# A scan layer on eight cores: one activation for x_proj's result, third buffers, and a new order of all engines

## The chip, the cores and the metric

One Trainium2 chip, all 8 NeuronCores. Every core runs the same program on its own image of the batch of 8; nothing is exchanged between cores. The metric is the device time of the slowest core in microseconds. Each core has a matmul engine (TensorE, PE in the profile), a vector engine (VectorE, DVE), an activation engine (ScalarE, ACT), GpSimd (POOL) and SyncE (SP), which here only issues DMAs. Every engine works through its own list of instructions in order; they meet through semaphores alone.

## The reference

Layer 0 makes, for one image of 128 channels and 128x128 pixels, four dilated convolutions, queries, keys and values, and a linear attention; layer 1 is a Mamba block over the 16384 pixels as one sequence. The part that matters here, with 256 inner channels and 16 states:

```python
xz = x @ W_in
xh, z = jnp.split(xz, 2, axis=-1)
xh = jax.nn.silu(_causal_conv_k2(xh, conv_w, conv_b))
x_dbl = xh @ W_x                      # 8 columns for dt, 16 of B, 16 of C
dt = jax.nn.softplus(dt_low @ W_dt + b_dt)
A = -jnp.exp(A_log)
...
dA = jnp.exp(dt_t[..., None] * A)
dBx = dt_t[..., None] * B_t[:, None, :] * x_t[..., None]
h = dA * h + dBx
y = jnp.einsum('bdn,bn->bd', h, C_t)
...
y = y * jax.nn.silu(z)
return y @ W_out
```

After it come a group norm over the whole image, a silu and a residual.

## The kernel before, in words

`phase_a` is layer 0; it leaves the attention's 17 rows `un_dram` and a folded input weight `w_xz`. `phase_c` is the group norm, the silu and the residual. The change is in `phase_b`, the Mamba block, which takes some three quarters of the time.

**Tiling.** The sequence is cut into 32 chunks (NCH) of 512 pixels (CH). The 256 inner channels lie on 128 partitions as two halves. For each of the 16 states, one scan per half (`run_scan`, line 1112, on VectorE) computes h = d_a*h + dbx over the chunk, starting at the last column of the chunk before.

**Stages of one chunk.** TensorE makes xh (`inner`, line 919) and z (`gated`, line 927) from `un`, two halves each, into the two banks of `p_ps`. ScalarE takes silu of each (`silu_x` line 759 to `xc`, `silu_z` line 767 to `zs`). TensorE makes x_proj (`project_x`, line 938): 64 rows of one bank, 0 to 31 the low rows of dt, 32 to 63 the rows of B and C. ScalarE moves them to `low_bc` in two activations: `rows` (line 783, rows 32 to 63) and `low` (line 776, rows 0 to 31, with a bias that sets row 0 to one). The B and C rows go to `bc_dram` (`store_bc`) and come back spread over all partitions: B by groups of four states (`load_b`, `b_all`, 3 slots), C by groups of two (`load_c`, `c_all`, 3 slots). `turn_bc` (line 948) turns the rows for `copy_bct`; `project_dt` (line 958) and `softplus` (line 800) make dt; GpSimd multiplies dt and xc (`make_dtx`, line 710); `copy_dtx` (line 808) puts dtx into PSUM for VectorE.

**States.** A state's decays exp(dt*A) come from ScalarE (`decay`, line 816) into `d_a`, two slots, so ScalarE is at most two scans ahead. Its product dtx*B is made on VectorE for the states of `ON_DVE` (line 1091) and on GpSimd for those of `ON_POOL` (line 686, 4 slots of `dbx_p`). A slot is written again only when the scan of the state that used it is done: the states of `ON_POOL` take the four slots in turn, and the first four of a chunk wait for the last users of the chunk before:

```python
def slot_user_before(states, i, slots):
    return (i - slots, 0) if i >= slots else (max(k for k in range(len(states)) if k % slots == i % slots), 1)
```

The sum over states gathers in `y_ps` in two ways. For the states of `WEIGHED`, GpSimd multiplies h by C (`weigh_out`, line 700, 4 slots of `hc`) and TensorE adds it (`add_state`, line 976). For those of `TURNED`, TensorE transposes h (`turn`, line 989, two parts, one for each bank of `p_ps`), ScalarE copies it with C as its scale (`weigh_turned`, line 832, 2 slots), and TensorE turns it back into the sum (`add_turned`, line 1001). D's skip opens the sum (`add_skip`, line 967). When all 16 states are in, VectorE gates with `zs` (`gate`, line 1122), TensorE makes the output (`out_product`, line 1013), ScalarE copies it (`copy_out`, line 842), SP stores it and VectorE takes its statistics.

**Order.** Nothing is planned at run time: the lists at the end of each engine's block are written out by hand, one iteration per chunk, and run across chunks. ScalarE's iteration km holds the silu and softplus of chunk km+1; TensorE's holds `inner`, `gated` and `project_x` of chunk km+2 at its end; GpSimd's last lines work for chunk km+1 already. `after(eng, name, runs)` waits until a stage has run so often. In the list of TensorE a call names the semaphores that free its bank.

Of the kernel before, what the change touches and what calls it, by code (L numbers as in the profile page):

```python
# [483 lines left out]
def phase_b(nc, t, w_xz, h, b_all, un_dram, gmat_dram, o_dram, bc_dram, moments):  # L484
# [6 lines left out]
    with ExitStack() as ctx:  # L491
# [9 lines left out]
        one_row = sb("one_row", [32, 1])  # L501
# [8 lines left out]
        xc = sb("xc", [128, 2, 2, CH])  # L510
        zs = sb("zs", [128, 2, 2, CH])
# [35 lines left out]
        wx_mm, low_done, rows_done, bc_stored = stage("wx_mm"), stage("low_done"), stage("rows_done"), stage("bc_stored")  # L547
# [33 lines left out]
        def _(sp):  # L581
# [9 lines left out]
            def load_b(km, g):  # L591
                if not 0 <= km < NCH:
                    return
                at = NB * km + g

                after(sp, "dbxp_done", products_through(ON_POOL, at - BSLOTS))
                after(sp, "dbxv_done", products_through(ON_DVE, at - BSLOTS))
                sp.dma_start(b_all[:, at % BSLOTS], bc_dram[km % 2, CG * g:CG * g + CG].partition_broadcast(128)
                             ).then_inc(b_in[at % BSLOTS], 16)

            def load_c(km, g):
                if not 0 <= km < NCH:
# [5 lines left out]
                             bc_dram[km % 2, S + CW * g:S + CW * g + wide].partition_broadcast(128)  # L608
                             ).then_inc(c_in[at % CSLOTS], 16)

            def store_bc(km):
                if not 0 <= km < NCH:
                    return
                after(sp, "rows_done", km + 1)
                sp.dma_start(bc_dram[km % 2], low_bc[32:64]).then_inc(bc_stored, 16)
# [54 lines left out]
        def _(pool):  # L670
# [33 lines left out]
            def make_dtx(km):  # L704
# [5 lines left out]
                nc.gpsimd.tensor_tensor(dtx[:, km % 2], dt[:, km % 2], xc[:, km % 2], ALU.mult).then_inc(dtx_done, 1)  # L710

            for km in range(-1, NCH):
                weigh_out(km, 1)
                weigh(km, 7)
                weigh_out(km, 2)
                weigh(km, 8)
                weigh_out(km, 3)
                weigh(km, 9)
                weigh_out(km, 5)
                weigh(km, 10)  # L720
                weigh_out(km, 6)
# [10 lines left out]
                weigh_out(km, 13)  # L732
# [6 lines left out]
        def _(act):  # L739
# [11 lines left out]
            def silu_x(km, half):  # L751
                if not 0 <= km < NCH:
                    return
                if half == 0:
                    nc.scalar.preload_act_table_set("silu_and_others")
                after(act, "skip_mm", km - 1)
                after(act, "dtx_done", km - 1)
# [12 lines left out]

            def low(km):
# [4 lines left out]
                nc.scalar.activation(low_bc[0:32], p_ps[0:32, 1], ACT.Identity, bias=one_row[:]).then_inc(low_done, 1)  # L776

            def rows(km):
                if not 0 <= km < NCH:
                    return  # L780
                after(act, "wx_mm", km + 1)
                after(act, "bc_stored", 16 * km)
                nc.scalar.activation(low_bc[32:64], p_ps[32:64, 1], ACT.Copy).then_inc(rows_done, 1)

            def copy_bct(km):
# [3 lines left out]
                nc.scalar.activation(c_t[:, km % 2], p_ps[:, 1, 0:SUB * 2 * S].rearrange("t (j n) -> t j n", j=SUB)[:, :, S + WS:],  # L789
                                     ACT.Copy).then_inc(bct_done, 1)  # L790

            def softplus(km):
                if not 0 <= km < NCH:
                    return
                nc.scalar.preload_act_table_set("softplus")
# [4 lines left out]
                nc.scalar.activation(dt[:, km % 2], p_ps[:], ACT.Softplus).then_inc(dt_done, 1)  # L800
                nc.scalar.preload_act_table_set("exp_and_others")
# [8 lines left out]
            def decay(km, n, half):  # L810
# [4 lines left out]
                after(act, "scan", 2 * S * km + 2 * n + half - 1)  # L815
                nc.scalar.activation(d_a[:, half], dt[:, km % 2, half], ACT.Exp,  # L816
                                     scale=a_neg[:, half, n:n + 1]).then_inc(a_done, 1)

            def weigh_turned(km, n, i):
# [11 lines left out]
                for j in (0, 1):  # L831
                    last = nc.scalar.activation(hct[:, run % TURN_SLOTS, 2 * i + j], p_ps[:, 1 - i, 256 * j:256 * j + 256],  # L832
# [3 lines left out]
            def copy_out(km):  # L836
# [5 lines left out]
                nc.scalar.activation(o_sb[:], p_ps[:, 1], ACT.Copy).then_inc(o_copied, 1)  # L842

            after(act, "consts", 4)
            for km in range(-1, NCH + 1):
                decay(km, 1, 0)
                decay(km, 1, 1)
                weigh_turned(km - 1, 15, 0)
                decay(km, 2, 0)
                weigh_turned(km - 1, 15, 1)  # L850
                decay(km, 2, 1)
                decay(km, 3, 0)
                decay(km, 3, 1)
# [10 lines left out]
                copy_bct(km + 1)
                decay(km, 5, 1)
                softplus(km + 1)
                decay(km, 6, 0)
                decay(km, 6, 1)
                copy_out(km - 1)
                decay(km, 7, 0)  # L870
                decay(km, 7, 1)
                weigh_turned(km, 0, 0)
# [483 lines left out]
```

## Time and profile before

| what | value |
|---|---|
| median of 3 runs | 2018.1 us (2017.36 to 2019.51) |
| profiled execution, its own time | 2017.59 us |
| its span on the slowest core, core 5 | 2015.8 us (cores 2007.6 to 2015.8) |
| PE busy | 1849.8 us, 92% of the span |
| DVE busy | 1554.7 us, 77% |
| ACT busy | 1508.2 us, 75% |
| POOL busy | 1504.3 us, 75% |
| first and last gate of phase B | 426.7 and 1908.5 us |

The shares are averages over three phases. In phase B alone, from 400 to 1850 us, each of the four engines is busy for 91 to 99% of the time. The mean granted clock is 0.965 to 0.968 on every core, and 1.00 in that stretch. A timeline row gives the start, the length from the first start to the last end of the instructions merged into it, the engine, line and operation, the tiles and shapes, how many, and, in brackets, how long the engine had been idle and what released it. Instructions of one engine overlap a little, so a length is somewhat more than the distance to the next start.

### The profile page before, as it was taken

What the parts mean: (1) busy time and instruction counts of PE and PEld (TensorE: products, weight loads), DVE (VectorE), ACT (ScalarE), POOL (GpSimd) and SP (SyncE); (2) the same over time, 40 slices, a digit from 0 to 9 for tenths busy, and PEclk for the clock granted to TensorE, in tenths of its full rate; (3) what the DMA queues carried; (4) which work ended last, traced back from release to release, by engine and by line L of the source; (5) the groups of instructions that cost most, each with busy time, mean ns of one, the idle gap of its engine ahead of it and who ended that gap; (6) DMA issues with size and microseconds to landing.
All of it is one profiled execution on the core that took longest, in us unless ns stands there. A gap on an engine that the chain in (4) does not pass through costs nothing. (4 is left out here: it accounts for less than half of the span.)

```text
span 2015.8 us, 30758 instructions; the slowest of 8 cores (2007.6 to 2015.8 us)
## 1 busy us (share of the span) xinstructions
PE 1849.8 (92%) x10279; PEld 1126.7 (56%) x10279; DVE 1554.7 (77%) x1525; ACT 1508.2 (75%) x2671; POOL 1504.3 (75%) x663
## 2 busy tenths in 40 slices
PE   6999993599999999999999999999999999999806
PEld 2444341266666666666666666666666666666502
DVE  1112122699999999999999999999999999999704
ACT  1223232699999999999999999998999999999503
POOL 2000000799999999999999999999999999999700
PEclk9999996699999999999999999999999999999957
DMA  7000011534444444444444444443444444444137
GB/s 188 5 5 5 4 25 33 170 129 134 144 152 147 135 134 136 145 152 139 134 135 144 139 149 144 145 134 134 134 135 152 146 145 135 134 137 145 45 99 255
DMA packets 56385, 246.85 MB, mean 122 GB/s; under 512 B 7814, under 2 KB 12821, under 8 KB 36774
## 3 DMA queue, kind: packets, MB, share of 16 engines
q1 hardware_dynamic: 53012, 235.32, 36.9%
q10 hardware_dynamic: 3218, 9.57, 1.3%
q8 instruction: 84, 1.38, 0.3%
q14 instruction: 71, 0.58, 0.1%
HBM read 223.72 MB, written 21.15 MB: 121 GB/s over the span
## 5 line engine op out<-in xcount | busy, mean ns | idle before, releaser
L686 POOL TENSOR_TENSOR dbx_p<-dtx,b_all 128x1024 f32<-128x1024 f32 x352 | 828.4, 2362 | 48.0 <-DVE h L1112 46.0
L1112 DVE TENSOR_TENSOR_SCAN h<-d_a,h,dbx_p 128x512 f32<-128x512 f32 x682 | 827.2, 1264 | 1.7 <-issue 0.4
L816 ACT ACTIVATE d_a<-dt,a_neg 128x512 f32<-128x512 f32 x1024 | 706.9, 695 | 143.3 <-DVE h L1112 141.8
L700 POOL TENSOR_TENSOR hc<-h,c_all 128x1024 f32<-128x1024 f32 x256 | 602.5, 2360 | 9.5 <-DVE h L1112 6.7
L1001 PE MATMUL y_ps<-ident,hct 128*128 128x128 f32 x4096 | 501.3, 276 | 10.7 <-ACT hct L832 10.7
L976 PE MATMUL y_ps<-hc,ident 128*128 128x512 f32 x1024 | 487.9, 599 | 0.0
L1001 PEld LDWEIGHTS y_ps<-ident,hct 128*128 128x128 f32 x4096 | 477.3, 192 | 15.7 <-issue 15.7
L832 ACT ACTIVATE hct<-p_ps,c_t 128x256 f32<-128x256 f32 x1024 | 419.0, 472 | 2.3 <-PE p_ps L989 2.3
L1112 DVE TENSOR_TENSOR_SCAN h<-d_a,h,dbx_v 128x512 f32<-128x512 f32 x310 | 379.0, 1264 | 24.0 <-ACT d_a L816 23.9
L989 PEld LDWEIGHTS p_ps<-ident,h 128*128 128x128 f32 x2048 | 238.9, 141 | 116.7 <-issue 76.5
L989 PE MATMUL p_ps<-ident,h 128*128 128x128 f32 x2048 | 289.0, 274 | 5.0 <-ACT hct L832 3.5
L976 PEld LDWEIGHTS y_ps<-hc,ident 128*128 128x128 f32 x1024 | 176.9, 190 | 184.5 <-issue 161.7
L671 POOL MEMSET ident<- 128x128 f32 x1 | 0.2, 209 | 317.3 <-POOLq L54 317.3
L295 PE MATMUL conv_ps<-image,w_taps 128*32 128x512 f32 x1440 | 222.6, 595 | 0.0
L1091 DVE TENSOR_TENSOR dbx_v<-dtx_ps,b_all 128x1024 f32<-128x1024 f32 x160 | 188.3, 1210 | 14.9 <-ACT dtx_ps L808 14.9
L392 DVE RECIPROCAL k_inv<-k_nrm 128x4 f32<-128x4 f32 x32 | 5.7, 178 | 231.3 <-ACT k_nrm L244 231.3
L295 PEld LDWEIGHTS conv_ps<-image,w_taps 128*32 128x32 f32 x1440 | 63.6, 109 | 127.6 <-issue 126.9
L919 PE MATMUL p_ps<-un,w_xz 49*128 49x512 f32 x128 | 66.9, 645 | 47.0 <-DMA un<-un_dram 47.0
L255 ACT ACTIVATE s_sb<-s_ps 1x512 f32<-1x512 f32 x32 | 18.8, 587 | 117.8 <-PE s_ps L309 117.8
L710 POOL TENSOR_TENSOR dtx<-dt,xc 128x1024 f32<-128x1024 f32 x32 | 75.6, 2364 | 23.0 <-ACT dt L800 23.0
L1122 DVE TENSOR_TENSOR y<-y_ps,zs 128x1024 f32<-128x1024 f32 x32 | 39.2, 1224 | 41.0 <-PE y_ps L976 41.0
L927 PE MATMUL p_ps<-un,w_xz 49*128 49x512 f32 x128 | 66.7, 642 | 0.2 <-ACT xc L759 0.2
(128 smaller groups left out, 1349.1 us busy)
## 6 DMA issues: line engine op xcount, KB each, us to landing
b_all<-bc_dram SPq DMA_DIRECT2D x128, 1024.0 KB, 5.8
c_all<-bc_dram SPq DMA_DIRECT2D x128, 512.0 KB, 7.8
image<-in_x SPq DMA_DIRECT2D x4, 2048.0 KB, 18.6
o_dram<-o_sb SPq DMA_DIRECT2D x32, 256.0 KB, 7.6
h<-o_dram SPq DMA_DIRECT2D x8, 1024.0 KB, 11.5
out<-r_t ACTq DMA_DIRECT2D x8, 1024.0 KB, 6.6
un<-un_dram SPq DMA_DIRECT2D x64, 34.0 KB
bc_dram<-low_bc SPq DMA_DIRECT2D x32, 64.0 KB, 1.6
```

Source lines behind the costliest of these rows:

```text
L295: return nc.tensor.matmul(conv_ps[BR * (i + 1):BR * (i + 2), p], w_taps[:, i, n, :], image[:, y1:y1 + ROWS, x1:x1 + W], start=False, stop= ...
L686: nc.gpsimd.tensor_tensor(dbx_p[:, i % POOL_SLOTS], dtx[:, km % 2], b_all[:, at % BSLOTS, n % CG].unsqueeze(1).broadcast_to([128, 2, CH]), ...
L700: nc.gpsimd.tensor_tensor(hc[:, run % HC], h[:, n], c_all[:, at % CSLOTS, i % CW].unsqueeze(1).broadcast_to([128, 2, CH]), ALU.mult).then_ ...
L710: nc.gpsimd.tensor_tensor(dtx[:, km % 2], dt[:, km % 2], xc[:, km % 2], ALU.mult).then_inc(dtx_done, 1)
L816: nc.scalar.activation(d_a[:, half], dt[:, km % 2, half], ACT.Exp, scale=a_neg[:, half, n:n + 1]).then_inc(a_done, 1)
L832: last = nc.scalar.activation(hct[:, run % TURN_SLOTS, 2 * i + j], p_ps[:, 1 - i, 256 * j:256 * j + 256], ACT.Identity, scale=c_t[:, km % ...
L919: nc.tensor.matmul(p_ps[:, 1 - half], w_xz[:, 128 * half:128 * half + 128], un[:, p], start=True, stop=True).then_inc(xh_mm[half], 1)
L976: last = nc.tensor.matmul(y_ps[:, half], ident[:], hc[:, run % HC, half], start=False, stop=(n == Y_ORDER[-1]))
L989: last = nc.tensor.transpose(p_ps[:, 1 - i, 256 * j + 128 * half:256 * j + 128 * half + 128], h[:, n, half, c0:c0 + 128], ident[:])
L1001: last = nc.tensor.matmul(y_ps[:, half, 128 * j:128 * j + 128], hct[:, (NT * km + ti) % TURN_SLOTS, j, 128 * half:128 * half + 128], ident ...
L1091: nc.vector.tensor_tensor(dbx_v[:, i % DVE_SLOTS], dtx_ps[:], b_all[:, at % BSLOTS, n % CG].unsqueeze(1).broadcast_to([128, 2, CH]), ALU.m ...
L1112: nc.vector.tensor_tensor_scan(h[:, n, half], d_a[:, half], dbx, zero_col[:] if km == 0 else h[:, n, half, CH - 1:CH], ALU.mult, ALU.add). ...
```

## The change

It does seven things.

- `rows` and `low` become one activation on 64 rows (`low`), with a bias column of 64 rows; `rows_done` goes, and SP's store and `turn_bc` wait for `low_done`.
- `xc` and `zs` have three buffers for two; `bc_dram` has a slot for each chunk instead of two.
- The table loads of ScalarE leave the functions and stand in its list, still four in an iteration, now also where the functions return at once.
- Banks and the count of `d_a` and `p_ps` get names, with the values that they had.
- VectorE makes the products of states 5, 6, 9, 12, 15 instead of 4, 5, 6, 11, 14; turned are 0, 6, 7, 10, 12, 13, 14, 15 instead of 0, 4, 7, 8, 11, 12, 14, 15.
- The lists of all five engines are laid anew.
- SP stores the output ahead of the second B load, and makes the second C load after the fourth B load.

```diff
-ON_DVE = [4, 5, 6, 11, 14]
+ON_DVE = [5, 6, 9, 12, 15]
-TURNED = [0, 4, 7, 8, 11, 12, 14, 15]
+TURNED = [0, 6, 7, 10, 12, 13, 14, 15]
-Y_ORDER = [1, 2, 3, 0, 5, 4, 6, 7, 8, 9, 11, 12, 10, 14, 15, 13]
+Y_ORDER = [1, 2, 3, 4, 5, 0, 6, 7, 10, 8, 12, 13, 9, 14, 15, 11]
+DA, PB, XB, ZB = 2, 2, 3, 3
+INNER_BANK, GATED_BANK, DT_BANK, TURN_BANK = (1, 0), (1, 0), (0, 1), (1, 0)
+X_BANK, TBC_BANK, OUT_BANK = 1, 1, 1
...
             def low(km):
                 if not 0 <= km < NCH:
                     return
                 after(act, "wx_mm", km + 1)
                 after(act, "dt_mm1", km)
-                nc.scalar.activation(low_bc[0:32], p_ps[0:32, 1], ACT.Identity, bias=one_row[:]).then_inc(low_done, 1)
-
-            def rows(km):
-                if not 0 <= km < NCH:
-                    return
-                after(act, "wx_mm", km + 1)
                 after(act, "bc_stored", 16 * km)
-                nc.scalar.activation(low_bc[32:64], p_ps[32:64, 1], ACT.Copy).then_inc(rows_done, 1)
+                after(act, "bct_mm", km)
+                nc.scalar.activation(low_bc[:], p_ps[0:64, X_BANK], ACT.Identity, bias=one_row[:]).then_inc(low_done, 1)
```

SP's list, per iteration:

```diff
                 store_bc(km + 1)
                 load_c(km, 3)
                 load_b(km + 1, 0)
+                store_o(km - 1)
                 load_b(km + 1, 1)
                 load_b(km + 1, 2)
                 load_c(km + 1, 0)
-                load_c(km + 1, 1)
                 load_un(km + 2)
                 load_b(km + 1, 3)
-                store_o(km - 1)
+                load_c(km + 1, 1)
                 load_c(km + 1, 2)
```

GpSimd's list after the change (before: out 1, product 7, out 2, 8, out 3, 9, out 5, 10, out 6, 12, 13, out 9, 15, dtx, out 10, 0 to 3 of the next chunk, out 13):

```python
weigh_out(km, 1)
weigh_out(km, 2)
weigh(km, 7)
weigh(km, 8)
weigh_out(km, 3)
weigh(km, 10)
weigh(km, 11)
weigh_out(km, 4)
weigh_out(km, 5)
weigh_out(km, 8)
weigh(km, 13)
make_dtx(km + 1)
weigh(km, 14)
weigh(km + 1, 0)
weigh(km + 1, 1)
weigh(km + 1, 2)
weigh(km + 1, 3)
weigh_out(km, 9)
weigh(km + 1, 4)
weigh_out(km, 11)
```

VectorE's list up to state 12 after the change (before: statistics between 3a and 3b, then the gate, products 4 and 5, 4a to 5b, products 6 and 11, 6a to 7b, product 14); the rest is scans in order:

```python
run_scan(km, 3, 1)
run_scan(km, 4, 0)
weigh(km, 5)
gate(km - 1)
run_scan(km, 4, 1)
weigh(km, 6)
statistics(km - 2)
run_scan(km, 5, 0)
...
run_scan(km, 7, 0)
weigh(km, 9)
weigh(km, 12)
run_scan(km, 7, 1)
...
run_scan(km, 12, 0)
weigh(km, 15)
run_scan(km, 12, 1)
```

ScalarE's list after the change, up to state 8 (before: both parts of 15 weighed after 1b and 2a; silu of x, the copy of dtx and silu of z between 4a and 4b; `rows` and `low` between 4b and 5a; `copy_bct` between 5a and 5b; softplus between 5b and 6a; `copy_out` after 6b):

```python
decay(km, 1, 0)
weigh_turned(km - 1, 14, 0)
decay(km, 1, 1)
weigh_turned(km - 1, 14, 1)
decay(km, 2, 0)
decay(km, 2, 1)
weigh_turned(km - 1, 15, 0)
decay(km, 3, 0)
weigh_turned(km - 1, 15, 1)
decay(km, 3, 1)
decay(km, 4, 0)
copy_dtx(km)
decay(km, 4, 1)
decay(km, 5, 0)
nc.scalar.preload_act_table_set("silu_and_others")
silu_x(km + 1, 0)
silu_x(km + 1, 1)
silu_z(km + 1, 0)
silu_z(km + 1, 1)
nc.scalar.preload_act_table_set("exp_and_others")
decay(km, 5, 1)
low(km + 1)
decay(km, 6, 0)
decay(km, 6, 1)
copy_bct(km + 1)
decay(km, 7, 0)
decay(km, 7, 1)
nc.scalar.preload_act_table_set("softplus")
softplus(km + 1)
nc.scalar.preload_act_table_set("exp_and_others")
decay(km, 8, 0)
decay(km, 8, 1)
copy_out(km - 1)
```

Behind it the weighed parts stand between the decays: 0 after 9b and 10a, 6 after 11a and 11b, 7 both after 12a, 10 both after 13a, 12 after 14a and 14b, 13 after 15b and 0a of the next chunk.

TensorE's list after the change, from the middle of an iteration to its end (before, at the end: `turn` 15 part 0, `add_state` 10, `turn` 15 part 1, `add_turned` 14 and 15, both halves of `inner`, `add_state` 13, `gated`, `project_x`):

```python
add_turned(km, 10)
turn(km, 13, 0, ("turned0", NT * km + 5))
add_state(km, 8)
turn(km, 13, 1, ("turned1", NT * km + 5))
add_turned(km, 12)
turn(km, 14, 0, ("turned0", NT * km + 6))
turn(km, 14, 1, ("turned1", NT * km + 6))
add_turned(km, 13)
turn(km, 15, 0, ("turned0", NT * km + 7))
add_state(km, 9)
turn(km, 15, 1, ("turned1", NT * km + 7))
add_turned(km, 14)
add_turned(km, 15)
inner(km + 2, 0, ("dt_done", 1) if km == -1 else ("turned0", NT * km + 8))
add_state(km, 11)
inner(km + 2, 1, ("dt_done", 1) if km == -1 else ("turned1", NT * km + 8))
gated(km + 2, 0, ("xh_silu0", km + 3))
gated(km + 2, 1, ("xh_silu1", km + 3))
project_x(km + 2, ("z_silu0", km + 3))
```

The iteration opens, as before, with the skip, the turned B and C rows and dt; then come states 1, 2, the output of the chunk before, state 3, both parts of turn 0, states 4 and 5, turn 6, sum 0, turn 7, sum 6, turn 10, sum 7, turn 12.

## Rows read from the trace of the kernel before

**Rows 1.** Who waited for whom, 400 to 1850 us: total us, times, longest.

```profile
POOL dbx_p L686 <- DVE h L1112: 45.6, 61, 1.1
```

**Rows 2.** The gate, all 32, with first and last start; and gate 30.

```profile
L1122 DVE TENSOR_TENSOR y<-y_ps,zs x32: 1197/1225/1226, 426.7 to 1908.5; 128x1024 f32<-128x1024 f32 x32
...
1864.63 1.20 DVE L1122 TENSOR_TENSOR y<-y_ps,zs 128x1024 f32<-128x1024 f32 x1
```

**Rows 3.** Timeline of VectorE, 970 to 1009 us: start, length, engine, line, tiles.

```profile
970.35 1.20 DVE L1091 TENSOR_TENSOR dbx_v<-dtx_ps,b_all 128x1024 f32<-128x1024 f32 x1
971.47 7.20 DVE L1112 TENSOR_TENSOR_SCAN h<-d_a,h,dbx_p 128x512 f32<-128x512 f32 x6
...
989.37 1.28 DVE L1112 TENSOR_TENSOR_SCAN h<-d_a,h,dbx_p 128x512 f32<-128x512 f32 x1
...
997.74 1.25 DVE L1112 TENSOR_TENSOR_SCAN h<-d_a,h,dbx_p 128x512 f32<-128x512 f32 x1
...
1001.86 1.22 DVE L1122 TENSOR_TENSOR y<-y_ps,zs 128x1024 f32<-128x1024 f32 x1 [1.09 <-PE y_ps L976]
...
1008.48 1.28 DVE L1112 TENSOR_TENSOR_SCAN h<-d_a,h,dbx_v 128x512 f32<-128x512 f32 x1 [0.45 <-ACT d_a L816]
```

**Rows 4.** Timeline of ScalarE, 999 to 1012 us, the chunk work between decays.

```profile
999.03 0.69 ACT L816 ACTIVATE d_a<-dt,a_neg 128x512 f32<-128x512 f32 x1 [0.48 <-DVE h L1112]
999.74 1.28 ACT L755 ACT_TABLE_LOAD   x1
1001.04 1.27 ACT L759 ACTIVATE xc<-p_ps,conv_b 128x512 f32<-128x512 f32 x2
...
1003.86 0.60 ACT L767 ACTIVATE zs<-p_ps 128x512 f32<-128x512 f32 x1
...
1005.76 0.69 ACT L816 ACTIVATE d_a<-dt,a_neg 128x512 f32<-128x512 f32 x1
1006.48 0.59 ACT L783 ACTIVATE low_bc<-p_ps 32x512 f32<-32x512 f32 x1
1007.10 0.68 ACT L776 ACTIVATE low_bc<-p_ps,one_row 32x512 f32<-32x512 f32 x1
1007.68 0.67 ACT L816 ACTIVATE d_a<-dt,a_neg 128x512 f32<-128x512 f32 x1
...
1009.09 1.28 ACT L795 ACT_TABLE_LOAD   x1
...
1011.43 1.28 ACT L801 ACT_TABLE_LOAD   x1
```

**Rows 5.** Timeline of GpSimd, 990 to 997 us: two products of the next chunk, then out 13.

```profile
990.83 4.68 POOL L686 TENSOR_TENSOR dbx_p<-dtx,b_all 128x1024 f32<-128x1024 f32 x2 [0.42 <-DVE h L1112]
995.45 2.37 POOL L700 TENSOR_TENSOR hc<-h,c_all 128x1024 f32<-128x1024 f32 x1
```

**Rows 6.** DMA issues of a B group: how many, KB each, median us to landing.

```profile
b_all<-bc_dram SPq DMA_DIRECT2D x128, 1024.0 KB, 5.8
```

**Rows 7.** Timeline of TensorE, 989 to 1004 us: sums, transposes, inner and z products.

```profile
989.32 1.95 PE L1001 MATMUL y_ps<-ident,hct 128*128 128x128 f32 x16
991.11 0.60 PE L989 MATMUL p_ps<-ident,h 128*128 128x128 f32 x4
991.55 1.88 PE L976 MATMUL y_ps<-hc,ident 128*128 128x512 f32 x4
993.27 0.60 PE L989 MATMUL p_ps<-ident,h 128*128 128x128 f32 x4
...
997.93 1.98 PE L919 MATMUL p_ps<-un,w_xz 49*128 49x512 f32 x4
999.84 1.98 PE L976 MATMUL y_ps<-hc,ident 128*128 128x512 f32 x4
1001.78 1.98 PE L927 MATMUL p_ps<-un,w_xz 49*128 49x512 f32 x4
```

**Rows 8.** Timeline of VectorE, chunk 0: its first two products.

```profile
377.36 2.36 DVE L1091 TENSOR_TENSOR dbx_v<-dtx_ps,b_all 128x1024 f32<-128x1024 f32 x2 [7.39 <-ACT dtx_ps L808]
```

More of the change, by code:

```diff
@@ L613, in store_bc @@
                     return
-                after(sp, "rows_done", km + 1)
-                sp.dma_start(bc_dram[km % 2], low_bc[32:64]).then_inc(bc_stored, 16)
+                after(sp, "low_done", km + 1)
+                sp.dma_start(bc_dram[km], low_bc[32:64]).then_inc(bc_stored, 16)
                 after(sp, "bc_stored", 16 * (km + 1))
@@ L753, in silu_x @@
                     return
[L754 to L757, printed above, removed]
+                after(act, "skip_mm", km - XB + 1)
+                after(act, "dtx_done", km - XB + 1)
                 after(act, f"xh_mm{half}", km + 1)
-                nc.scalar.activation(xc[:, km % 2, half], p_ps[:, 1 - half], ACT.Silu, bias=conv_b[:, half:half + 1]
+                nc.scalar.activation(xc[:, km % XB, half], p_ps[:, INNER_BANK[half]], ACT.Silu, bias=conv_b[:, half:half + 1]
                                      ).then_inc(xh_silu[half], 1)
@@ L764, in silu_z @@
                     return
-                after(act, "gate_done", km - 1)
+                after(act, "gate_done", km - ZB + 1)
                 after(act, f"z_mm{half}", km + 1)
-                nc.scalar.activation(zs[:, km % 2, half], p_ps[:, 1 - half], ACT.Silu).then_inc(z_silu[half], 1)
-                if half == 1:
-                    nc.scalar.preload_act_table_set("exp_and_others")
+                nc.scalar.activation(zs[:, km % ZB, half], p_ps[:, GATED_BANK[half]], ACT.Silu).then_inc(z_silu[half], 1)
             def low(km):
@@ L814, in decay @@
                     after(act, "dt_done", km + 1)
-                after(act, "scan", 2 * S * km + 2 * n + half - 1)
-                nc.scalar.activation(d_a[:, half], dt[:, km % 2, half], ACT.Exp,
+                run = 2 * S * km + 2 * n + half
+                after(act, "scan", run - DA + 1)
+                nc.scalar.activation(d_a[:, run % DA], dt[:, km % 2, half], ACT.Exp,
                                      scale=a_neg[:, half, n:n + 1]).then_inc(a_done, 1)
@@ L855, in _ @@
+                decay(km, 4, 1)
+                decay(km, 5, 0)
+                nc.scalar.preload_act_table_set("silu_and_others")
                 silu_x(km + 1, 0)
                 silu_x(km + 1, 1)
-                copy_dtx(km)
                 silu_z(km + 1, 0)
                 silu_z(km + 1, 1)
-                decay(km, 4, 1)
-                rows(km + 1)
+                nc.scalar.preload_act_table_set("exp_and_others")
+                decay(km, 5, 1)
                 low(km + 1)
-                decay(km, 5, 0)
@@ L864, in _ @@
[L864 to L866 removed]
                 decay(km, 6, 0)
                 decay(km, 6, 1)
[L869 removed]
+                copy_bct(km + 1)
                 decay(km, 7, 0)
                 decay(km, 7, 1)
[L872 to L873 removed]
+                nc.scalar.preload_act_table_set("softplus")
+                softplus(km + 1)
+                nc.scalar.preload_act_table_set("exp_and_others")
@@ L937, in project_x @@
                 for half in range(2):
-                    last = nc.tensor.matmul(p_ps[0:64, 1], w_x[:, half], xc[:, km % 2, half], start=(half == 0),
+                    last = nc.tensor.matmul(p_ps[0:64, X_BANK], w_x[:, half], xc[:, km % XB, half], start=(half == 0),
                                             stop=(half == 1))
@@ L966, in add_skip @@
                 for half in range(2):
-                    last = nc.tensor.matmul(y_ps[:, half], diag_d[:, half], xc[:, km % 2, half], start=True, stop=False)
+                    last = nc.tensor.matmul(y_ps[:, half], diag_d[:, half], xc[:, km % XB, half], start=True, stop=False)
                 last.then_inc(skip_mm, 1)
@@ L988, in turn @@
                         c0 = (2 * i + j) * 128
-                        last = nc.tensor.transpose(p_ps[:, 1 - i, 256 * j + 128 * half:256 * j + 128 * half + 128],
+                        last = nc.tensor.transpose(p_ps[:, TURN_BANK[i], 256 * j + 128 * half:256 * j + 128 * half + 128],
                                                    h[:, n, half, c0:c0 + 128], ident[:])
@@ L1012, in out_product @@
                 for half in range(2):
-                    last = nc.tensor.matmul(p_ps[:, 1], w_out[:, half], y[:, half], start=(half == 0),
+                    last = nc.tensor.matmul(p_ps[:, OUT_BANK], w_out[:, half], y[:, half], start=(half == 0),
                                             stop=(half == 1))
```

144 lines of the change are left out of this document (67 added, 77 removed).

## The prediction

> **What bounds the kernel now.** I write 5a and 5b for the scan of state 5 over channel half 0 and 1, d5b for its decay on ScalarE, w5 for its product on VectorE, p5 for its product on GpSimd, o5 for state times C on GpSimd, S5 for its sum on TensorE, T5 and A5 for its transposes and sums if it is turned, and a stroke (p2') for the next chunk. I read four views. First the busy shares (table above): no engine stands out, so nothing can be read from them. Second, who waited for whom in the steady stretch [rows 1]: GpSimd waits for scans 1.5 us a chunk (45.6 over 30.3 chunks), and no wait that a third buffer of xc or zs would shorten is listed. Third, the gates [rows 2]: from gate 0 at 426.7 to gate 30 at 1864.63 there are 30 periods of 47.93 us; the last takes 44 because nothing follows it. One more or one less microsecond in the period is 30 us of the time. Fourth, the timelines of a chunk, which say what closes the period. On VectorE scans follow each other every 1.19 us ((7.20 - 1.26)/5) and a product takes 1.12 [rows 3]; in the stretch after state 3 it waits 1.09 for the gate and then for decays, 0.45 at 5a. Those decays are late because ScalarE must do, in this order, a table load, two silu, the copy of dtx, two silu, a table load, d4b, B's and C's rows, the low rows, d5a [rows 4]. So the period is a ring of ScalarE's chunk work (3a at 997.74 to 5a at 1008.48) and of VectorE's scans from there round to 3a. GpSimd has 20 products at 2.31 [rows 5], 46.2, and is not it.
>
> **The change, part by part.** *One activation.* The row copy goes: 0.62 us (1006.48 to 1007.10) on that ring. The joined one takes what the low rows take now, 0.68, since 128-row decays of the same 512 columns take 0.69 [rows 4]. It now also waits for the stored rows and the transposes of the chunk before, done some 40 us earlier: nothing. *Third buffers, 32 slots in bc_dram.* No wait on either is in the view; nothing. *Table loads.* Still four a chunk; eight more in the two last iterations, where ScalarE has no silu or softplus to do; nothing. *Counts.* 5 and 11 products, 8 and 8 states stay, so every engine keeps its work. *SP's queue.* The store of o now stands ahead of the second B load and waits for its copy, some 15 us after the gate; that B group is wanted by p4' some 39 us after the gate and lands in 5.8 [rows 6]. The second C load stands behind the fourth B load, which waits for p3'; it lands about 8 us ahead of o3', which starts 16 us after p3' ends. Both free.
>
> *ScalarE's ring anew.* 4a to d5a 1.29 (997.74 to 999.03), to the table load 0.71, to silu 1.30, to the z product 0.74, to the second z silu 2.08 (1001.78 to 1003.86, now with no copy of dtx beside it), to d5b 1.90, to scan 5b 0.80 (1007.68 to 1008.48) [rows 3, 4, 7]: 8.82. VectorE has about 7.5 of work there (three scans, two products, the gate and the statistics). Then 5b to 8a: d5b, low, d6a, 6a is 1.30 after 5b; 6b 1.19; to d7b 1.29; table load 0.71; softplus to the next load 2.34; d8a 1.30; 8a 0.80: 8.93, against 8.2 of VectorE's work (five scans, two products). 8a to 14b: 13 steps of 1.19 and w15, 16.59. 14b to 4a: 11 steps, 13.09. Sum 47.43, half a microsecond better than 47.93. This is where the row copy's 0.62 goes.
>
> Here a page of the Trainium skill can be weighed. The rows show a table load 0.02 after the decay ends, 1.28 long, and the next activation 0.02 behind it [rows 4]. "ScalarE: Activation LUTs", section What ACT_TABLE_LOAD costs, gives the same 1,283 ns but adds about 1,380 ns of drain at every switch; with four switches the ring would be an estimated 5.5 us longer, now and after. The rows have no room for a drain, so the sum goes by 1.30.
>
> *A second ring.* p2' writes the slot that 14b reads last (four slots, dealt in order of GpSimd's states), and GpSimd runs p1', p2', p3', o9, p4', o11. So o9 is no earlier than 14b. In the new TensorE order S9 stands between T15.0 and T15.1, ahead of A14, A15, the inner product I0, S11, I1; gate and silu wait behind. In the old order o13 had the same place on GpSimd, but S13 came after A15 and the inner products and found it done two microseconds before (997.8 against 999.84 [rows 5, 7]). The new ring, from the rows:
> 1. 14b to p2': 1.46 (989.37 to 990.83) [rows 3, 5].
> 2. p2', p3' 4.62, o9 2.37, hand-over to TensorE: 7.11. No row shows GpSimd releasing TensorE; the hand-overs near it are 0.06 to 0.17, I take 0.12.
> 3. S9 1.72 and 0.10 for starting after a wait; T15.1 0.44; A14 1.79; A15 1.88 with a change of block; I0 1.05 (1.91 for the pair less two passes of 0.43): 6.98 [rows 7].
> 4. S11 1.94; I1 1.12 (a block of four passes lasts 1.98, two passes fewer 0.86) and 0.10 to ScalarE (from 1001.78 + 1.98 to 1003.86); silu 0.69; then the second z product 0.06 + 1.12 + 0.10: 5.13.
> 5. z silu to d5b 1.90, to 5b 0.80: 2.70.
> 6. 5b to 8a 8.93. 7. 8a to 14b 16.59.
> Sum 48.90. If all restarts and changes of block vanish behind loads of weights (0.3) and scans go at their closest (1.17), it is 48.4; without any hand-over at 2 and 4 it is 48.2; with ScalarE late by a little in the turned stretch, 49.1. I take 48.7, the middle of 48.9 and 48.4. Both rings are closed by waits in the code, so the longer one sets the period: 48.7 against 47.93, 0.77 more, 30 times: +23.1 us. What was ScalarE's 0.5 us gain turns into VectorE waiting at the gate.
>
> TensorE's own chain doesn't cover it: from softplus through out, the sums and turns to T15.0 is some 26 us, which reaches S9 1.2 us ahead of o9. GpSimd's 46.2 leaves it idle 2.4 a chunk, before p1' and o8.
>
> *Start and end.* In chunk 0 VectorE sits 7.39 us waiting for the copy of dtx [rows 8], which stands behind silu that wait for un of chunk 1. The copy is now ahead of them and 4 no longer needs it, so 4, w5, w6 and 5a are done while ScalarE waits; 5b then starts where 4b does now. 8a of chunk 0 comes some 4 us earlier, but by ring two gate 0 only 1.3; un(1) is issued ahead of one C load, so up to 3 us more. I take -2.5 (0 to -4). The last period, without a p2', stays at 44: 0.
>
> **Sum.** Profiled execution 2017.6 (span 2015.8 and 1.8 around it); +23.1 - 2.5 = 2038.2. The median of the runs is 0.5 higher: 2038.
>
> **The rivals.**
> *Ring two doesn't close (faster).* Place: the wait of S9 for o9. If TensorE reaches S9 later than o9 ends, or the terms 1 to 5 are together 1.3 us shorter than I add them, the ring of ScalarE at 47.43 decides: -0.5 x 30 - 2.5 = 2000. For it: without any hand-over or restart (0.20, 0.12, 0.40 and 0.36 at 1 to 4, 0.12 at each of three decays, 0.26 for scans at 1.17) ring two is 47.2, and TensorE reaches S9 only 1.2 us early. Against: each hand-over is a row. Chance 0.16.
> *Nothing changes.* Ring two is at its floor, 48.0 to 48.1, and the start gives that back; or the buffers and the joined copy are all there is, and they save nothing. 2018, within 0.2%. Chance 0.12.
> *Slower still.* The store of o on SP's queue holds the B load so long that p4' or w5' waits for it. It decides only if the copy of o comes over 15 us later than I place it; then each microsecond is one per period, and 0.7 of it gives 2038 + 21, some 2060. Chance 0.03.
> *Forecast*: 0.69.
>
> **How the numbers follow.** About 0.2% (4 us) is what a measurement of this kernel tells from no change. The forecast's own range goes from 48.2 with -4 (2022) to 49.1 with 0 (2053, a little under it for a start that always gains something): 2022 to 2050. To hold 8 in 10 the whole range reaches down through "nothing changes" and a part of the faster case: 2010 to 2050, leaving out most of the faster rival (0.13) and the worst (0.05). Slower: 0.69 + 0.03, less a little at the low end of the forecast that falls within 0.2%: 0.71. Same: 0.13. Faster: 0.16.
>
> **What would show it.** Right: gates 48.4 to 49.0 apart; a wait of TensorE for o9 of about 1.2 us at S9 in each chunk; GpSimd waiting for scans about 2.4 us a chunk, at p1' or p2' and o8; the gate still waiting for S11 by 1 us or more; 5b and 8a waiting for decays by about 0.5 and 0.7; no wait of TensorE or VectorE for a DMA; VectorE's 7.39 us in chunk 0 gone. Wrong: gates under 47.9 apart with S9 finding o9 done; then ring two was mis-added, by the hand-overs first. A period over 49.1 with p4' waiting for B would be SP's queue.

## The result and the profile after

The change makes the kernel slower: 2047.7 us (median; lowest 2047.35) beside 2018.0 for the kernel before on the same chip, ratio 1.0147, 95% interval 1.0132 to 1.0163. The forecast was 2038. Some executions of most kernels were disturbed on one die and took longer; the numbers here are from the others, and where few were left the lowest time stands.

The profiled execution takes 2047.62 us (span 2045.8, core 2), 30.0 more than that of before. The gates say where. First the gate with the first and last start of its 32, then the timeline of VectorE: two gates, and between them every wait of one chunk.

```profile
L1119 DVE TENSOR_TENSOR y<-y_ps,zs x32: 1224/1225/1226, 423.2 to 1939.0; 128x1024 f32<-128x1024 f32 x32
```

```profile
1010.76 1.23 DVE L1119 TENSOR_TENSOR y<-y_ps,zs 128x1024 f32<-128x1024 f32 x1 [1.41 <-PE y_ps L972]
...
1016.58 3.64 DVE L1109 TENSOR_TENSOR_SCAN h<-d_a,h,dbx_v 128x512 f32<-128x512 f32 x3 [0.51 <-ACT d_a L809]
...
1025.42 2.46 DVE L1109 TENSOR_TENSOR_SCAN h<-d_a,h,dbx_p 128x512 f32<-128x512 f32 x2 [0.59 <-ACT d_a L809]
...
1040.89 2.43 DVE L1109 TENSOR_TENSOR_SCAN h<-d_a,h,dbx_p 128x512 f32<-128x512 f32 x2
...
1054.54 2.46 DVE L1109 TENSOR_TENSOR_SCAN h<-d_a,h,dbx_p 128x512 f32<-128x512 f32 x2 [0.50 <-ACT d_a L809]
...
1059.53 1.23 DVE L1119 TENSOR_TENSOR y<-y_ps,zs 128x1024 f32<-128x1024 f32 x1 [1.42 <-PE y_ps L972]
...
1065.36 3.64 DVE L1109 TENSOR_TENSOR_SCAN h<-d_a,h,dbx_v 128x512 f32<-128x512 f32 x3 [0.51 <-ACT d_a L809]
...
1074.20 2.46 DVE L1109 TENSOR_TENSOR_SCAN h<-d_a,h,dbx_p 128x512 f32<-128x512 f32 x2 [0.59 <-ACT d_a L809]
```

A clean period is 48.77 us (1010.76 to 1059.53), against 47.93 [rows 2]. The gate waits 1.41 instead of 1.09 [rows 3], and VectorE stands still 3.0 us a chunk in all: the gate, 3b, 5b and 8a. Next the list of waits between 450 and 1850 us (total, times, longest): who makes the gate late.

```profile
DVE h L1109 <- ACT d_a L809: 49.8, 91, 0.9
POOL dbx_p L689 <- DVE h L1109: 44.9, 29, 2.8
DVE y L1119 <- PE y_ps L972: 41.0, 29, 1.4
...
PE y_ps L972 <- POOL hc L703: 30.2, 29, 1.4
POOL hc L703 <- DVE h L1109: 27.5, 28, 1.9
ACT xc L760 <- PE p_ps L915: 27.2, 29, 0.9
```

The fourth line is the new one. TensorE waits for GpSimd once a chunk, 1.04 us (30.2/29), where the matmuls of the kernel before have no such line. GpSimd itself waits 2.5 us a chunk for scans (44.9 + 27.5 over 29): it is behind, but not for want of time. Three timelines of the same chunk show the wait in its place: GpSimd, TensorE, ScalarE.

```profile
1041.14 7.03 POOL L689 TENSOR_TENSOR dbx_p<-dtx,b_all 128x1024 f32<-128x1024 f32 x3 [1.47 <-DVE h L1109]
1048.13 2.35 POOL L703 TENSOR_TENSOR hc<-h,c_all 128x1024 f32<-128x1024 f32 x1
```

```profile
1050.53 1.98 PE L972 MATMUL y_ps<-hc,ident 128*128 128x512 f32 x4 [1.01 <-POOL hc L703]
1052.35 0.60 PE L985 MATMUL p_ps<-ident,h 128*128 128x128 f32 x4
1052.79 3.74 PE L997 MATMUL y_ps<-ident,hct 128*128 128x128 f32 x32
1056.46 1.12 PE L915 MATMUL p_ps<-un,w_xz 49*128 49x512 f32 x2
1057.51 1.98 PE L972 MATMUL y_ps<-hc,ident 128*128 128x512 f32 x4
1059.42 1.12 PE L915 MATMUL p_ps<-un,w_xz 49*128 49x512 f32 x2
```

```profile
1059.04 0.69 ACT L760 ACTIVATE xc<-p_ps,conv_b 128x512 f32<-128x512 f32 x1
1060.66 0.69 ACT L760 ACTIVATE xc<-p_ps,conv_b 128x512 f32<-128x512 f32 x1 [0.94 <-PE p_ps L915]
1061.50 0.60 ACT L768 ACTIVATE zs<-p_ps 128x512 f32<-128x512 f32 x1
1062.62 0.60 ACT L768 ACTIVATE zs<-p_ps 128x512 f32<-128x512 f32 x1 [0.53 <-PE p_ps L923]
1063.24 1.28 ACT L858 ACT_TABLE_LOAD   x1
1064.53 0.69 ACT L809 ACTIVATE d_a<-dt,a_neg 128x512 f32<-128x512 f32 x1
1065.16 0.67 ACT L777 ACTIVATE low_bc<-p_ps,one_row 64x512 f32<-64x512 f32 x1
```

Read them as one chain. GpSimd waits for scan 13b, makes p1', p2', p3' and only then o9, which ends at 1050.48. S9 starts 0.05 later, with the whole end of TensorE's list behind it. I1 at 1059.42 is then too late for ScalarE, which has the table in and waits 0.94 at the second silu, and 0.53 at the last z silu. Decay 5b comes at 1064.53, scan 5b at 1065.36, and from there VectorE's scans lead round to 14b and p2'.

The 30.0 us are, from the gates: gate 0 at 423.2, 3.5 earlier; thirty periods with a mean of 48.93 against 47.93, +30.0 (from gate 0 at 423.2 to gate 30 at 1891.1), of which the clean period makes 25.2 and longer chunks 4.8; the last period 47.92 against 43.9, +4.0; and -0.5 behind the last gate.

### The profile page after: what moved, and what is told of

Its sections match the earlier page's. It is cut to its first block and busy times, and to the rows that moved or that the text cites. A ratio compares the mean times of both kernels' runs of the same rounds, so it can differ in the third digit from the quotient of the medians.

```text
span 2045.8 us, 30697 instructions; the slowest of 8 cores (2038.5 to 2045.8 us)
## 1 busy us (share of the span) xinstructions
PE 1862.8 (91%) x10279; PEld 1124.1 (55%) x10279; DVE 1555.0 (76%) x1525; ACT 1503.4 (73%) x2647; POOL 1503.7 (74%) x663
## 5 line engine op out<-in xcount | busy, mean ns | idle before, releaser
L997 PE MATMUL y_ps<-ident,hct 128*128 128x128 f32 x4096 | 494.0, 275 | 0.0
L972 PEld LDWEIGHTS y_ps<-hc,ident 128*128 128x128 f32 x1024 | 183.1, 191 | 257.5 <-issue 193.8
L985 PE MATMUL p_ps<-ident,h 128*128 128x128 f32 x2048 | 278.8, 274 | 5.5 <-ACT o_sb L835 4.5
L915 PE MATMUL p_ps<-un,w_xz 49*128 49x512 f32 x128 | 74.8, 669 | 46.8 <-DMA un<-un_dram 46.8
L954 PE MATMUL p_ps<-low_bc,w_dt 32*128 32x512 f32 x128 | 70.3, 635 | 4.8 <-ACT c_t L783 4.6
```

Of the source, the lines that this page charges most:

```text
L915: nc.tensor.matmul(p_ps[:, INNER_BANK[half]], w_xz[:, 128 * half:128 * half + 128], un[:, p], start=True, stop=True).then_inc(xh_mm[half], 1)
L972: last = nc.tensor.matmul(y_ps[:, half], ident[:], hc[:, run % HC, half], start=False, stop=(n == Y_ORDER[-1]))
L985: last = nc.tensor.transpose(p_ps[:, TURN_BANK[i], 256 * j + 128 * half:256 * j + 128 * half + 128], h[:, n, half, c0:c0 + 128], ident[:])
L997: last = nc.tensor.matmul(y_ps[:, half, 128 * j:128 * j + 128], hct[:, (NT * km + ti) % TURN_SLOTS, j, 128 * half:128 * half + 128], ident ...
```

## The experiments

**Ring two, cut at TensorE.** S9 goes behind A14 in TensorE's list (and in the order of the states):

```diff
-Y_ORDER = [1, 2, 3, 4, 5, 0, 6, 7, 10, 8, 12, 13, 9, 14, 15, 11]
+Y_ORDER = [1, 2, 3, 4, 5, 0, 6, 7, 10, 8, 12, 13, 14, 9, 15, 11]
 turn(km, 15, 0, ("turned0", NT * km + 7))
-add_state(km, 9)
 turn(km, 15, 1, ("turned1", NT * km + 7))
 add_turned(km, 14)
+add_state(km, 9)
```

> The changed kernel with one sum moved in TensorE's list: the sum of state 9 behind the turned sum of 14 instead of between the two parts of turn 15. Theory (ring two: 14b, p2', p3', o9, S9, ... gate, silu, decays, 14b sets the period of 48.77): S9 leaves 2.2 us of that ring, it falls to about 46.6, and ScalarE's ring of 47.4 decides: period 47.4 to 47.7, time 2002 to 2012. Rival (ScalarE's new list itself, with the z silus uncovered and 5b and 8a late, sets the period): nothing changes, 2043 to 2050.

Measured: a clean period of 47.94 and 2019.6 us, ratio to before 1.0015 (1.0005 to 1.0025). TensorE's wait for GpSimd is gone. So 28 us of the 30 hang on where S9 stands. Period and time missed the ranges that were expected, since the period fell to 47.94 and not to 47.43.

**Ring two, cut at GpSimd.** o9 goes ahead of p0':

```diff
 weigh(km, 14)
+weigh_out(km, 9)
 weigh(km + 1, 0)
...
 weigh(km + 1, 3)
-weigh_out(km, 9)
 weigh(km + 1, 4)
```

> The changed kernel with one product moved in GpSimd's list: state 9 times C ahead of the four products of the next chunk that wait for slots, instead of behind them. Theory (ring two): o9 no longer hangs on 14b, the ring is gone (through o11 it is about 44), period 47.4 to 47.7, time 2002 to 2012. Rival (ScalarE's list): 2043 to 2050. If GpSimd's products of the next chunk become late by the one that now stands ahead of them, over 2050 with VectorE waiting for products.

Measured: 47.72 and 2011.5 us (lowest); the time lies in the range expected, the period just above it. The same ring, cut on another engine and with TensorE's list as in the change, frees a little more.

**Ring two, cut at the slots.** No list is touched; GpSimd's products get six slots instead of four, and xc and zs two buffers each to make room:

```diff
-DVE_SLOTS, POOL_SLOTS, TURN_SLOTS = 2, 4, 2
+DVE_SLOTS, POOL_SLOTS, TURN_SLOTS = 2, 6, 2
-DA, PB, XB, ZB = 2, 2, 3, 3
+DA, PB, XB, ZB = 2, 2, 2, 2
```

> The changed kernel with no list touched: six slots for GpSimd's products instead of four, and two buffers of xc and zs instead of three to make room. p2' then waits for 11 and p3' for 13 instead of 14 and 10. Theory (ring two closes through the reuse of the slot): o9 comes about 4.7 us earlier after its last scan, the ring falls to about 44, period 47.4 to 47.7, time 2002 to 2012. Rival (ScalarE's list): 2043 to 2050. If the third buffers were worth something it would be slower than the first two runs by that.

Measured: 47.72 and 2012.8, ratio 0.9959 (0.9926 to 0.9993), just above the range expected. p1' to p3' start as soon as GpSimd is free, and o9 is early without having been moved. Three cuts at three different arcs of the ring all win the loss back: it is this ring.

**The buffers alone.** The change with `XB` and `ZB` back at 2.

> The changed kernel with two buffers of xc and zs in place of three, nothing else. Theory: no wait of the kernel before or after stood on a buffer of xc or zs, so the third ones are worth nothing: the period stays 48.7 to 48.9 us and the time 2044 to 2050, the TensorE wait for GpSimd at S9 about 1.0 as before. Rival: the new orders need the third buffers (the silu of the next chunk would wait for the sum of the skip product or for the gate): a wait of ScalarE ahead of a silu grows by over 0.3 a chunk and the time is over 2056.

Measured: 48.79, 2047.6 us, ratio 1.0148 (1.0132 to 1.0164), TensorE's wait at S9 30.5 over 29. The third buffers carry nothing, and the six slots above owe nothing to them.

**A dose.** o9 is moved the other way, behind p4'.

```diff
-weigh_out(km, 9)
 weigh(km + 1, 4)
+weigh_out(km, 9)
```

> The changed kernel with o9 moved behind p4' in GpSimd's order: a dose of one GpSimd product (2.31 to 2.35 us, from the timeline) put on the arc p3' to o9 of ring two, with GpSimd's work otherwise the same. Theory, the ring sets the period: it takes the whole dose, 48.77 + 2.3 = 51.1, and the time is 2047.6 + 31 x 2.3 = some 2118 (2108 to 2124); GpSimd's added time shows again as its waits for scans, TensorE's wait at S9 grows to over 3. Rival, S9's wait only covers another limit or there is slack somewhere in the ring: a period under 50 and a time under 2085.

Measured: 2158.7 us (lowest), far over what was expected, yet the clean periods, seven of thirty, are 51.27: 2.50 more for a product of 2.35. The others are mostly 52.9. Their rows (list of waits; then a timeline of TensorE around one S9, then single stretches with the busy time of PE, PEld, DVE, ACT and POOL, the granted clock, DMA share and GB/s) show what is on top:

```profile
PE y_ps L972 <- POOL hc L703: 95.3, 27, 3.9
```

```profile
945.34 2.40 PE L972 MATMUL y_ps<-hc,ident 128*128 128x512 f32 x4 [3.51 <-POOL hc L703]
947.54 1.06 PE L985 MATMUL p_ps<-ident,h 128*128 128x128 f32 x4
948.39 4.59 PE L997 MATMUL y_ps<-ident,hct 128*128 128x128 f32 x32
```

```profile
940.00:947.00 7.00, 3.49 (x21) 2.46 (x20) 6.37 (x6) 4.63 (x10) 6.85 (x4) 0.98 0.70 225
947.00:951.00 4.00, 4.00 (x21) 3.46 (x20) 0.81 (x1) 2.36 (x5) 4.00 (x3) 0.60 0.48 130
951.00:960.00 9.00, 9.00 (x33) 4.19 (x33) 6.77 (x7) 6.07 (x9) 9.00 (x5) 1.00 0.00 2
```

After the wait of 3.51 the granted clock is halved, 2.4 to 1.2 GHz, for a few microseconds: A14 and A15 take 4.59 instead of 3.74. So the ring takes the dose whole, and a chunk with such a fall is some 1.5 to 1.65 longer still. The mean period is 52.56 for the 48.93 of the change: 30 x 2.5 = 75 us by the ring and 30 x (52.56 - 51.27) = 39 by longer chunks, less the 5 of longer chunks that the change has itself, make 109; the measured difference is 111.

**The joined activation alone**, in the kernel before, all else as it was:

```diff
-nc.scalar.activation(low_bc[32:64], p_ps[32:64, 1], ACT.Copy)
-nc.scalar.activation(low_bc[0:32], p_ps[0:32, 1], ACT.Identity, bias=one_row[:])
+nc.scalar.activation(low_bc[:], p_ps[0:64, 1], ACT.Identity, bias=one_row[:])
```

> The kernel before with one part of the change alone: B's and C's rows and the low rows leave PSUM in one 64-row activation; orders, states, buffers as before. Theory (the kernel before is bound by ScalarE's ring, on which the row copy's 0.62 us lie): period 47.93 less 0.62, 47.3, time 1998 to 2002. Rival (that stretch of ScalarE is covered by the wait at the gate or by GpSimd): 2014 to 2020.

Measured: 47.65 and 2011.0, ratio 0.997 (0.9958 to 0.9983). It gains 0.28 a chunk of the 0.62 that the row copy took, and lies between the theory's range and the rival's. ScalarE's timeline has the rest:

```profile
1005.76 0.20 ACT L784 ACTIVATE c_t<-p_ps 128x32 f32<-128x32 f32 x1 [0.39 <-PE p_ps L942]
```

ScalarE now reaches the copy of the turned rows 0.39 before TensorE has turned them.

**That wait taken away.** In the kernel above, `copy_bct` goes behind decay 5b.

```diff
-copy_bct(km + 1)
 decay(km, 5, 1)
+copy_bct(km + 1)
```

> The kernel before with the joined 64-row activation and with the copy of B's and C's turned rows moved behind decay 5b on ScalarE, so that it no longer waits 0.39 for TensorE to turn them. Theory, ScalarE's ring sets the period of the kernel with the joined activation (47.65): the wait goes, 47.25 to 47.35, and the time is 2010.9 - 30 x 0.35 = some 2000 (1998 to 2004). Rival, another ring holds there (the gate behind the sums of TensorE, or the inner and z products): 47.55 or more and 2008 to 2012.

Measured: 47.72 and 2014.5, ratio 0.9977 (0.9966 to 0.9988), over the ranges of theory and rival: nothing gained. The theory, that ScalarE's ring with that wait in it sets the period, fell. Timelines of VectorE and ScalarE:

```profile
1003.16 2.35 DVE L1085 TENSOR_TENSOR dbx_v<-dtx_ps,b_all 128x1024 f32<-128x1024 f32 x2 [0.23 <-ACT dtx_ps L803]
```

```profile
1007.92 0.69 ACT L811 ACTIVATE d_a<-dt,a_neg 128x512 f32<-128x512 f32 x1 [0.43 <-DVE h L1106]
```

Decay 5b now waits 0.43 for scan 4b, and VectorE's w4 ahead of it waited 0.23 for the copy of dtx, which stands between the silu. In the old order 4 is VectorE's own state, so ScalarE and VectorE wait for each other there. The 0.39 wait only covered it.

**TensorE relieved.** With ring two cut, TensorE is busy almost without a break. In the run with o9 early, one period and the list of its waits:

```profile
952.82:1000.54 47.72, 47.55 (x253) 30.83 (x252) 45.72 (x40) 43.19 (x78) 46.35 (x21) 1.00 0.41 141
```

```profile
PE p_ps L954 <- ACT c_t L783: 5.0, 28, 0.4
```

Three runs cut the sum of state 1 to one pass of 128 columns of one half, in the kernel with o9 early, in the change and in the kernel before; one cuts the sum of state 3 in the same way in the first of these.

```diff
+if n == 1:
+    nc.tensor.matmul(y_ps[:, 0, 0:128], ident[:], hc[:, run % HC, 0, 0:128], start=False,
+                     stop=False, skip_group_check=True).then_inc(y_mm, 1)
+    return
 for half in range(2):
```

> The changed kernel with o9 ahead of p0' (period 47.72), and of the sum of state 1 only one pass of 128 columns of one half is left (the rest of state 1 is left out of y): TensorE has some 1.5 us less to do a chunk, in a place on no arc of ring two. Theory: with ring two cut, TensorE itself is the bound (in the run where o9 alone was moved it is busy 47.55 of 47.72 and waits 0.17), so the period falls to the next limit, ScalarE's ring at 47.43 by the forecast: 47.2 to 47.5, some 2001 to 2005 us. Rival: ScalarE's ring with the chain of the inner and z products holds at 47.72 and TensorE only fills the time: 47.65 or more, 2009 to 2013.

> The changed kernel, nothing moved, and of the sum of state 1 only one pass of 128 columns of one half is left (the rest of state 1 is left out of y). Theory: ring two sets the period and S1 is on none of its arcs, so 1.5 us less work of TensorE gives nothing: period 48.7 to 48.8, TensorE's wait at S9 grows from 1.0 to 2.0 or more, time 2040 to 2055 (more if the longer wait brings more falls of the granted clock). Rival: the changed order is slow since it leaves TensorE more to do and to wait in: a period of 48.2 or less, under 2032.

> The kernel before, and of the sum of state 1 only one pass of 128 columns of one half is left (the rest of state 1 is left out of y). Theory of the forecast: ScalarE's ring sets the period of the kernel before, so it stays at 47.93 (47.85 to 47.95) and 2015 to 2019 us. Rival: TensorE sets it (busy 47.38 of 47.93, its waits 0.5 in all): the period falls below 47.6, under 2008.

> The changed kernel with o9 ahead of p0' (period 47.72), and of the sum of state 3 only one pass of 128 columns of one half is left (the rest of state 3 is left out of y). It is the twin of the run with the sum of state 1 cut short, which stands ahead of the out product and gave nothing (47.74, with a new wait of 1.3 for softplus at the out product); S3 stands behind it. Theory, a third ring: softplus, out product, TensorE's unbroken stretch from there to the last inner product, silu, z products, silu, table load, decays, scans, softplus; 1.5 us of it go with S3, so the period falls to the next limit: 47.3 to 47.55 (ScalarE's ring, 47.43 by the forecast), some 2000 to 2006 us. Rival: the ring that holds 47.72 does not run through TensorE's stretch behind the out product: 47.68 or more, 2009 to 2013.

Measured, in this order: 47.74 (2011.9 us, ratio 0.9969, 0.9958 to 0.9981), 48.77 (2047.8, 1.0151, 1.0107 to 1.0195), 47.98 in clean chunks (2030.2, lowest), 47.74 (2012.0, 0.9973, 0.996 to 0.9986). Nowhere does 1.5 us less work shorten the period. The kernel before with S1 cut is even 12 us longer than uncut, over the range expected: eleven falls of the granted clock lengthen its chunks (last section). Where the saved work goes is in the lists of waits, for o9 early with S1 cut, the change with S1 cut, and o9 early with S3 cut:

```profile
PE p_ps L1013 <- ACT dt L793: 38.3, 29, 1.3
```

```profile
PE p_ps L1013 <- ACT dt L793: 34.8, 28, 1.3
PE y_ps L976 <- POOL hc L703: 30.6, 29, 1.4
```

```profile
PE p_ps L989 <- ACT o_sb L835: 26.4, 29, 0.9
PE p_ps L989 <- ACT hct L825: 5.7, 29, 0.4
```

What TensorE saves at S1 it waits at the out product for softplus (1.3), and at S3 for the copy of out and then ScalarE's copies of turned states (0.9 and 0.2). So the amount of TensorE's work is not the bound, though it looks full. Both expectations for o9 early fell: neither less work ahead of the out product nor less behind it brings the period down to ScalarE's 47.43. From 12.5 us after softplus begins, TensorE runs on unbroken in these three kernels with o9 early (uncut, S1 cut, S3 cut) up to the last inner product, whichever way it got there. That a third ring closes through that stretch, silu, decays, scans and softplus at 47.7 is read from these timelines and not shown: no run cut the stretch itself, so what holds 47.72 is open. In the change with S1 cut, S9 still waits 1.05 and not the 2.0 that was expected, since softplus holds the out product.

**The last period.** In the kernel with o9 early, the last chunk alone has its copy of out behind decay 5b instead of 8b.

```diff
 decay(km, 5, 1)
+if km == NCH - 1:
+    copy_out(km - 1)
...
-copy_out(km - 1)
+if km != NCH - 1:
+    copy_out(km - 1)
 decay(km, 9, 0)
```

> The changed kernel with o9 ahead of p0' (as in the run where that alone was changed, period 47.72, last period 47.62), and in the last chunk alone the copy of out moved from behind decay 8b to behind decay 5b. Theory: the last period is long since TensorE's first transposes wait there for that copy, 14.9 us after the gate against 9.5 in the kernel before; with the copy earlier the last period falls to 43 to 45 and nothing else moves: period 47.72, time 2011.5 - 3.6 = some 2008 (2006.5 to 2009.5). Rival: the last period is set by the scans or by the lower granted clock alone, so it stays over 46.5 and the time is 2010.5 to 2012.5.

Measured: last period 48.65, 2014.3 us (lowest 2013.25), over the ranges of theory and rival. The theory fell: ScalarE now comes to the copy too soon, waits 5.3 there for out and so makes scan 6a 3.6 late; a sum of TensorE then waits 3.6 for GpSimd, and the last period is 1.0 longer than without the move.

## Why the prediction was right in its sign and 10 us short

The forecast for the profiled execution was 2038.2, and it took 2047.6. The 9.4 us between them are 2.1 of the period (48.77 for 48.7, 30 times), 4.8 of longer chunks and 4.0 of the last period, less 1.0 at the start and 0.5 behind the last gate.

**Ring two** was the right mechanism, shown by three cuts and a dose. Its terms stand against the rows above. 14b starts at 1042.06 (1040.89 + 1.17), and p2' at 1043.49, within p1' to p3' that follow without a gap.

| term | forecast | measured |
|---|---|---|
| 1: 14b to p2' | 1.46 | 1.43 |
| 2: p2' to S9 | 7.11 | 7.04 (1043.49 to 1050.53) |
| 3: S9 to S11 | 6.98 | 6.98 (to 1057.51) |
| 4: S11 to the last z silu | 5.13 | 5.11 (to 1062.62) |
| 5: to 5b | 2.70 | 2.74 (to 1065.36) |
| 6: 5b to 8a | 8.93 | 8.84 (to 1074.20) |
| 7: 8a to 14b, one period on | 16.59 | 16.63 (1042.06 + 48.77 = 1090.83) |
| sum | 48.90 | 48.77 |

The measured terms run once round, so that their sum is the period by itself; the test is term by term, and none is off by more than 0.09. The seven terms as summed were 0.13 over, and the 48.7 taken, the middle between it and a sum without restarts, is 0.07 under. That the middle came so near is luck: the restarts in term 3 came to the digit and scans did not go closer (term 7); what was shorter were terms 2 and 6. GpSimd waits at p1', for 13b; p2' starts 0.17 after 14b ends, the hand-over that p1' shows after 13b, so the two ways are one length. The waits named (1.2 at S9, 2.4 of GpSimd, 1 or more at the gate, 0.5 and 0.7 at 5b and 8a) came as 1.04, 2.5, 1.41, 0.51 and 0.59. One was not named: 0.50 at 3b.

**Joined activation, buffers.** The activation of 64 rows takes 0.67, for the 0.68 taken. The buffers are worth nothing, as costed. The 0.62 of the row copy is not worth 0.5 a chunk, though: alone it gave 0.28.

**The faster rival's size** failed. It was put at 47.43 and 2000; every kernel with ring two cut by GpSimd or by more slots stays at 47.72 and 2011 to 2013. The forecast had the number in its hands: TensorE's own chain reaches S9 1.2 us ahead of o9, and 48.9 - 1.2 = 47.7. It was used to defend ring two and not read as the next bound; that this chain is what holds 47.72 is likely from the number and not shown.

**The start.** Gate 0 is 3.5 earlier for the 2.5 taken. The 7.39 of chunk 0 are gone, and 5b waits 5.28 in their place, where the forecast put it.

**The last period** was the step that failed most plainly: "without a p2', stays at 44: 0" was +4.0. TensorE waits 4.5 there for the copy of out before its first transpose, then its clock is at half. The list of waits and the windows of the last chunk:

```profile
PE p_ps L985 <- ACT o_sb L835: 4.5, 1, 4.5
```

```profile
1891.00:1906.00 15.00, 9.20 (x21) 3.63 (x20) 14.85 (x14) 10.12 (x13) 15.00 (x7) 0.97 0.17 57
1906.00:1913.00 7.00, 7.00 (x16) 3.97 (x17) 6.99 (x6) 4.67 (x9) 7.00 (x4) 0.58 0.10 37
1913.00:1939.00 26.00, 26.00 (x198) 22.41 (x195) 12.09 (x11) 20.79 (x41) 12.48 (x5) 1.00 0.01 1
```

Seven microseconds at 0.58 lose 2.9. In the kernel before softplus and the copy of out stand two states earlier, TensorE waits 1.1 for that copy, and the clock does not fall. The longer wait, 3.4, and the clock's 2.9 are together more than the 4.0, and the run that moved the copy did not bring the period back, so how the 4.0 divide is open.

**No term at all** stood for the longer chunks, +4.8. Four of them, 49.71, 49.77, 50.45 and 49.76, hold falls of the clock; they are 1.0, 1.0, 1.7 and 1.0 longer than a clean one, 4.6 in all.

**Table loads.** In the change the load at 1063.24 follows the silu that ends at 1063.22 by 0.02, and decay 5b stands 1.29 behind it, as in [rows 4]. "ScalarE: Activation LUTs" of the Trainium skill, section What ACT_TABLE_LOAD costs, adds a drain of about 1,380 ns to each switch; no run here has room for one, and the sum without it came out within 0.13.

## What to carry to other kernels

When every engine is busy for over 90%, write the kernel down as rings: follow the waits from one instruction round to the same instruction of the next chunk, sum the arcs from rows, and rank all rings you find, since the next one limits what a cut gives back (here 48.77, then 47.72, and not 47.43). An engine that looks full is not thereby the bound: take some of its work away and see whether the time falls or a wait opens. To tell whether a ring is the cause, cut it at several arcs and lengthen it once by a known piece; and a new order that lets an early sum wait for a late product is repaired by moving one line: o9 ahead of p0' gives 2011.5, and the joined activation alone in the old order, 2011.0, is as good.

## What the hardware showed that was not expected

TensorE's granted clock falls from its upper level to its lower one, 2.4 to 1.2 GHz, for three to four microseconds in single chunks. In the change one such fall, in windows and in TensorE's timeline:

```profile
912.00:914.00 2.00, 2.00 (x5) 0.67 (x4) 1.79 (x2) 1.06 (x2) 2.00 (x2) 1.00 0.00 0
914.00:917.00 3.00, 3.00 (x6) 0.91 (x6) 3.00 (x4) 2.31 (x4) 3.00 (x3) 0.70 0.00 0
917.00:919.00 2.00, 2.00 (x4) 0.38 (x3) 1.49 (x2) 1.09 (x3) 2.00 (x2) 0.59 0.00 0
```

```profile
903.22 1.98 PE L972 MATMUL y_ps<-hc,ident 128*128 128x512 f32 x4 [1.02 <-POOL hc L703]
...
915.14 3.63 PE L934 MATMUL p_ps<-xc,w_x 128*64 128x512 f32 x4
```

x_proj takes 3.63 here and 1.93 at the upper level. The wait at S9 had ended 12 us before, and the profile shows PE busy without a break in between; three of the four falls of the change between 475 and 1850 us stand in that place. With o9 behind p4' it is otherwise: 21 of 22 falls begin late in the wait of 3.5 at S9 or within 1.5 us of its end.

Counted on the profiled core over that stretch, kernels that give TensorE more waits have more falls: none before (about 0.5 us of waits a chunk), none or one in the four kernels with o9 early or six slots that were left whole or had one sum cut, 2 with S9 late; 4 in the change and 3 with two buffers (1.04 at S9), 6 in the change with S1 cut (1.2 more, for softplus), 11 in the kernel before with S1 cut (1.2 more), 22 with o9 behind p4' (3.5). On all eight cores together it is 0 before, 23 in the change and 69 in the kernel before with S1 cut. Each loses about 1.7 us of TensorE's time and lengthens the period by some 1 to 1.7. But o9 early with S1 cut also waits 1.3 and has 3 falls on eight cores, and o9 early alone has one fall 43 us behind the last wait, one of 0.17. So neither the length of the wait nor its place settles it; what does is open.

"Advanced Engine Details and Errata" of the Trainium skill, section Clock Domains, says that the PE array's clock is gated to 1.2 GHz when idle. The level agrees (passes of 0.43 become 0.85); here, though, it also fell in an engine that had not been idle for 12 us.
